# Attention: the products on the batch in front of it, issued in parts of three or four matmuls

### What is the reference?

```python
x = x + tanh(g_xattn) * xattn(layernorm(x), ctx, Wq, bq, Wk, bk, Wv, bv, Wo, bo)
#   attn = softmax(q @ k.T * 16 ** -0.5);  o = attn @ v;  o @ Wo + bo
x = x + tanh(g_ffn) * ffn(layernorm(x), ...)
#   normed = h * rsqrt(mean(h * h) + 1e-8) * norm_weight
#   shared = relu(normed @ sw1 + sb1) @ sw2 + sb2
#   probs = sigmoid(normed @ router_w.T);  top 2 of 8;  h = relu(normed @ ew1 + eb1) @ ew2 + eb2
```

### Which lines change?

The pieces of work on the batch in front are issued in parts, each after the values of a step of its own. A WO piece is four parts of three matmuls, a TN piece two parts of two transposes; the logits and the places stay whole. The steps change too: WO in steps 2, 3, 5, 6 and 9, 10, 12, 13 (before: 2 and 9), TN in 19, 20 and 21, 22 (before: 17 and 20), the logits in 25 (24), the places in 29 (28). VectorE reads a piece in its order at the step of the last part, and normalizes after step 16 (13). The order of the matmuls within a piece and their number do not change.

```diff
-        POST_AT = [2, 9, 17, 20, 24, 28]
-        NORM_AT = 13
+        POST_PARTS = (4, 4, 2, 2, 1, 1)
+        PARTS_AT = ((2, 3, 5, 6), (9, 10, 12, 13), (19, 20), (21, 22), (25,), (29,))
+        POST_AT = [steps[-1] for steps in PARTS_AT]
+        NORM_AT = 16
...
+        def part_slot(b, s):
+
+            return next(((i, steps.index(s)) for i, steps in enumerate(PARTS_AT) if b > 0 and s in steps), None)
...
+            WO_TERMS = [(a, b, k) for k in range(KD) for a, b in PASSES]
+
             def post(n, i):
+                for part in range(POST_PARTS[i]):
+                    post_part(n, i, part)
+
+            def post_part(n, i, part):
                 kind, t = POST[i]
-                dst = bank()
+                dst = mb_bank(fill[0]) if part else bank()
                 if kind == WO:
-                    pe.wait_ge(on_split, KD * (n + 1))
-                    for u in range(2):
-                        cols = slice((2 * t + u) * P, (2 * t + u + 1) * P)
-                        last = product(dst[:, u * D:(u + 1) * D], lambda a, k: on_p[a][:, k, cols],
-                                       lambda a, k: wo_p[a][:, k, :])
+                    if part == 0:
+                        pe.wait_ge(on_split, KD * (n + 1))
+                    u, first_half = part // 2, part % 2 == 0
+                    cols = slice((2 * t + u) * P, (2 * t + u + 1) * P)
+                    for a, b, k in WO_TERMS[0:3] if first_half else WO_TERMS[3:6]:
+                        last = mm(dst[:, u * D:(u + 1) * D], on_p[a][:, k, cols], wo_p[b][:, k, :],
+                                  start=(a, b, k) == WO_TERMS[0], stop=(a, b, k) == WO_TERMS[-1])
...
-                last.then_inc(post_done, 1)
+                if part == POST_PARTS[i] - 1:
+                    last.then_inc(post_done, 1)
...
                         values(w, prob_3)
-                        if (i := post_slot(b, s)) is not None:
-                            post(b - 1, i)
+                        if (at := part_slot(b, s)) is not None:
+                            post_part(b - 1, *at)
```

More of the change, by code:

```diff
@@ L1835, in prep @@
                 last.then_inc(fill_done, 1)
+            WO_TERMS = [(a, b, k) for k in range(KD) for a, b in PASSES]
             def post(n, i):
+                for part in range(POST_PARTS[i]):
+                    post_part(n, i, part)
+            def post_part(n, i, part):
                 kind, t = POST[i]
-                dst = bank()
+                dst = mb_bank(fill[0]) if part else bank()
                 if kind == WO:
-                    pe.wait_ge(on_split, KD * (n + 1))
-                    for u in range(2):
-                        cols = slice((2 * t + u) * P, (2 * t + u + 1) * P)
-                        last = product(dst[:, u * D:(u + 1) * D], lambda a, k: on_p[a][:, k, cols],
-                                       lambda a, k: wo_p[a][:, k, :])
-                elif kind == TN:
[L1847 to L1852, removed]
+                    if part == 0:
[5 more added lines that the diff above has]
+                                  start=(a, b, k) == WO_TERMS[0], stop=(a, b, k) == WO_TERMS[-1])
+                elif kind == TN:
+                    if part == 0:
+                        pe.wait_ge(normed_done, n + 1)
+                    for k in range(KD):
+                        at = (part * KD + k) * P
+                        last = nc.tensor.transpose(dst[:, at:at + P],
+                                                   normed[:, n * QT + 2 * t + part, k * P:(k + 1) * P], ident[:, :])
                 elif kind == PLACES:
```

### What did one profiled run look like?

The page is one execution under the profiler, slowest core; times in us unless marked ns, Lnnn a source line. Parts: engine busy times, 40 slices in busy tenths (PEclk is TensorE's granted clock), DMA queues, the critical chain, the costliest instruction groups (busy, mean ns, idle before and its releaser), DMA issues.

```text
span 649.9 us, 13079 instructions
## 1 busy us (share of the span) xinstructions
PE 625.4 (96%) x4709; PEld 447.0 (69%) x4709; DVE 411.8 (63%) x760; ACT 526.0 (81%) x866; POOL 152.0 (23%) x183
## 2 busy tenths in 40 slices
PE   5999899999999999999999999999999999999995
PEld 4888522233333333333699999999999999989995
DVE  5998502032433334245788669878788888878785
ACT  4777699999999999999645657897988979797850
POOL 4674410001204102210421300421223121404100
PEclk9999999999999999999999999999999999999998
DMA  7999907492989494830201997868777787975084
GB/s 229 319 353 329 337 11 92 55 114 34 204 224 142 88 106 63 150 131 1 58 17 51 230 298 235 261 216 278 248 261 251 239 266 228 293 265 169 21 276 133
DMA packets 75203, 118.24 MB, mean 182 GB/s; under 512 B 11172, under 2 KB 55928, under 8 KB 73976
## 3 DMA queue, kind: packets, MB, share of 16 engines
q1 hardware_dynamic: 66912, 102.38, 58.1%
q0 software_dynamic: 4416, 13.13, 7.2%
q10 hardware_dynamic: 3800, 1.79, 1.1%
HBM read 85.75 MB, written 31.52 MB: 180 GB/s over the span
## 4 chain that ended last, share of the span: by engine, by line
PE 57%; DVE 13%; ACT 13%; DMA 7%; issue 7%; SPq 2%; POOL 1%; ACTq 0%; DVEq 0%
PE pv L1905 20%; PE sc L1870 14%; PE sc L1776 9%; DMA b_sb<-in_L_ffn_eb 5%; PE sc L2034 4%; PE pv L2034 3%; ACT h_f L1078 3%; ACT h_p L1081 3%; ACT w_p L1032 3%; DVE w_p L1489 3%; DVE h_p L1620 3%; PE mb L1776 1%; PE sc L1834 1%; DVE w_p L1494 1%; DMA w_raw<-in_L_xattn_Wv 1%
## 5 line engine op out<-in xcount | busy, mean ns | idle before, releaser
L1048 ACT ACTIVATE prob<-sc 128x1024 f32<-128x1024 f32 x172 | 169.7, 1194 | 5.8 <-PE sc L1870 3.5
L1078 ACT ACTIVATE h_f<-sc,b_sb 128x256 f32<-128x256 f32 (+1 forms) x232 | 94.2, 483 | 61.4 <-issue 22.6
L1776 PE MATMUL sc<-xt_p,w_p 128*128 128x256 f32 x1104 | 141.2, 284 | 2.4 <-DVE xt_p L1137 1.0
L1776 PEld LDWEIGHTS sc<-xt_p,w_p 128*128 128x128 f32 x1104 | 133.8, 190 | 5.5 <-DVE xt_p L1137 4.1
L1870 PEld LDWEIGHTS sc<-q_stack,k_stack 48*128 48x128 f32 x512 | 45.1, 183 | 110.6 <-ACT prob L1048 60.7
L1870 PE MATMUL sc<-q_stack,k_stack 48*128 48x512 f32 x512 | 106.4, 474 | 0.5 <-ACT prob L1048 0.4
L914 POOL DMA_INDIRECT y_tok<-y_sb,y_row x36 | 56.8, 1578 | 197.5 <-DVE y_sb L1640 193.0
L1081 ACT ACTIVATE h_p<-sc,b_sb 128x256 fp32r<-128x256 f32 (+1 forms) x232 | 95.6, 501 | 0.0
L1620 DVE TENSOR_TENSOR h_p<-h_f,h_p 128x512 fp32r<-128x512 f32 x104 | 70.5, 687 | 32.6 <-ACT h_p L1081 32.4
L1905 PE MATMUL pv<-prob,v 128*17 128x512 f32 x688 | 90.3, 598 | 0.1
L1048 ACT ACTIVATE clip<-sc 128x1024 f32<-128x1024 f32 x84 | 88.6, 1198 | 1.7 <-PE sc L1870 1.7
(11 more groups left out here) (273 smaller groups left out, 655.0 us busy)
## 6 DMA issues: line engine op xcount, KB each, us to landing
w_raw<-in_L_ffn_ew SPq DMA_DIRECT2D x42, 1024.0 KB, 6.3
k_stack<-k_rows SPq DMA_DIRECT2D x36, 256.0 KB, 11.0
k_rows<-stage_p SPq DMA_DIRECT2D x24, 256.0 KB, 4.4
q_stack<-q_rows SPq DMA_DIRECT2D x36, 128.0 KB, 11.1
y_tok<-zero_t POOLq DMA_DIRECT2D x8, 512.0 KB, 22.2
w_raw<-in_L_ffn_sw SPq DMA_DIRECT2D x4, 1024.0 KB, 7.4
y_all<-y_tok SPq DMA_DIRECT2D x8, 512.0 KB, 8.0
x_in<-slot_x SPq DMA_DIRECT2D x15, 257.0 KB, 2.8
```

The costliest lines, as they stand in the source:

```text
L1048: nc.scalar.activation(prob_3[w % 3][u % 2][:, :, :], sc[u % 3][:, :, :], ACT.Exp, scale=SCALE).then_inc(exp_done, 1)
L1078: last = nc.scalar.activation(copy[:, m % len(ms), :], src[:, m % len(ms), :], ACT.Relu, bias=b1_sb[s % 3][:, m:m + 1])
L1776: last = mm(dst, lhs(a, k), rhs(b, k), start=(i == 0), stop=(i == len(todo) - 1))
```

### How long did it take before?

| | |
|---|---|
| time, median of 3 | 652.11 us |
| the profiled execution | 651.67 us, span 649.9 us |
| TensorE busy (matmul) | 625.4 us, 96% |
| ScalarE busy | 526.0 us, 81% |
| VectorE busy | 411.8 us, 63% |
| mean granted TensorE clock | 0.997 |

### Faster or slower?

The edit cost 0.56% of the run time.

The change made the kernel slower. In comparisons on the same chip the kernel with it took 654.72 us (median of 23 runs), the kernel before 651.49 us (23 runs); the ratio is 1.0056, with a 95% interval of 1.0042 to 1.007. The profiled execution has a span of 653.1 us against 649.9 us.

A forecast was written before the change was run, and what follows sets the result against it. ScalarE was taken to pace steps at 1.84 us, with TensorE slack of 0.19 to 0.20 us. Loss per batch falling from 2.0 to about 0.9 to 1.0 us gains 3.3 us over three: 648.8 us, range 646.6 to 650.8.

The forecast's parts named there:

- The gain from spreading: In attention, WO work spread over steps uses TensorE's slack: about 1.1 us gained a batch, 3.3 us over three.
- What bounds the steps: Attention steps: ScalarE sets 1.84 us; TensorE, when behind, needs 1.64 us; a whole WO piece idles ScalarE 0.86 us.
- Four parts of about 0.40 us: On TensorE, a WO piece of 1.61 us spreads into four parts of about 0.40 us, with no matmul added.
- The sum: Per batch: 3.2 us of WO work, 2.3 us slack, 0.6 us ahead, 0.3 us wait; 0.9 to 1.0 us stays lost.
- The later TN, logits and places are small enough for the slack: Attention's later steps: these pieces fit TensorE's slack of 0.19 to 0.20 us a step; no loss counted.
- The wait around step 8 for VectorE's read of `pv`: Around step 8 the values wait for VectorE to read pv, estimated at 0.3 us.
- The way to the other side that I named: Late normalization at step 19, places delaying turning out after step 31: 1.5 us lost a batch, about 653.5 us; slower: 0.05.
- That attention's end comes through: Feed-forward starts from attention's last values by the load of the biases, so the 3.3 us gain should reach the end.

### Why was the prediction wrong?

I forecast 648.8 us (646.6 to 650.8), a gain of 3.3 us; the kernel went from 651.49 to 654.72 us. The main cause of the slowdown is where the later work was put, and not that it was split: with all pieces whole, the output projection at its old steps, and only the transposes, logits, places and normalization at the new, later steps, attention was 2.44 us longer, of the 3.40 us by which the change made it longer (by the starts of its steps in the traces). The gain from spreading, which was to outweigh such things, did not exist with four parts of three matmuls: that alone made it 0.55 us longer. Between a gain of 3.3 us and a loss of 3.40 us lie 6.7 us: 3.85 us are the spreading (3.3 not gained, 0.55 lost), 2.44 us the later work, and 0.41 us the last parts of the projection being later and the transposes being split.

- **What bounds the steps: right.** ScalarE sets 1.84 us a step; TensorE, when behind, needs 1.64 to 1.65 us; a whole projection piece of 1.60 us stalls ScalarE. Where whole pieces were put back, ScalarE again stalled six times, by 0.86 to 0.96 us.
- **"Four parts of about 0.40 us": the step that failed.** A part of three matmuls took 0.55 us. Every group put in by itself costs 0.20 us beyond its matmuls: 3, 6 and 12 matmuls cost 0.55, 0.90 and 1.60 us, or 0.20 + 0.117 each. I had divided 1.60 by four. Eight parts a batch are 4.4 us in place of 3.2, 1.2 us a batch or 3.6 us in all, which is more than the 3.3 us that I forecast. The sum had a slip besides: 3.2 us of work and 0.3 of waiting, less 2.3 of slack and 0.6 ahead, leave 0.6 us lost a batch and not 0.9 to 1.0, a gain of 4.2 us; with 4.4 us in place of 3.2 they leave 1.8 us, against the 2.0 us lost before. Split into four at the same first steps, with nothing else changed, the projection made attention 0.55 us longer. In two parts of six instead of four of three, with the rest of the change kept, attention was 1.69 us shorter than with the change, and its steps 0 to 15 were 0.30 us shorter over three batches than with the projection whole at its old steps and the rest late: a little spreading gained a little. The cost of a part stayed at 0.55 us when the parts stood behind the scores rather than behind the values.
- **What the 0.20 us is.** Inside a group, matmuls follow each other every 0.117 us though each weight load is recorded with 0.188 us: from the third matmul on, a load starts with the matmul ahead of its own. At the edges it is otherwise. The second matmul starts 0.223 us after the first, its load 0.107 us after it, and the scores' first load and matmul start 0.208 us after the last one of the group. That is 0.106 and 0.091 us beyond 0.117, and together the 0.20. Ahead of the group nothing is added: it starts 0.523 us after the last matmul of the values, as the scores do where no group stands between. So the cost sits at the edges of a group, where a load starts later than it does inside, and not ahead of the first load as one load's length that nothing hides. Why loads start later there stays open: no run changed the form of the weights or the load alone. The Trainium skill, in TensorE: Matmul & The Clock Gate, section "Step-by-step: what each phase is for", states that weight loads are pulled ahead of matmuls in flight when the row groups don't conflict or when they go to a background buffer. The trace agrees within a group (loads of 0.188 us, matmuls 0.117 us apart); at the start of a group it does not show a load pulled ahead, as the part's first load and first matmul both start at 202.34 us.
- **"The later TN, logits and places are small enough for the slack": failed too.** More than 1 us of the loss is a wait at the end. The places now stood in the last batch's step 29, where the transposes of the next stage use the same PSUM bank; TensorE waited 1.33 us for VectorE to read it. With logits and places one step earlier the wait was gone and attention 1.04 us shorter. The rest is slack left unused: TensorE can be only about 0.6 us behind before ScalarE stalls (an estimate: a step of 3.25 us in place of 1.84 stalled it by 0.86), and it cannot save up slack. With the transposes whole and moved from steps 17 and 20 to 20 and 22, steps 17 to 19 ran at ScalarE's pace with TensorE waiting part of the time, and then the work came in a heap: steps 16 to 23 took 15.28 us instead of 14.74, 1.63 us over three batches.
- **The wait around step 8 for VectorE's read of `pv`: a little small.** I put it at 0.3 us. The step was 2.05 to 2.11 us, 0.40 to 0.46 above 1.65. Of that, 0.24 us was there before the change (the step was 1.89 us). The other 0.2 is VectorE's order: it read the projection and took the statistics (1.87 us) right ahead of the turning out. With the projection's read moved away from there the step was 1.89 us.
- **The way to the other side that I named**, a normalization too late for the transposes of step 19 and places that hold up VectorE's turning out after step 31, had the right engine and the wrong places. The transposes of step 19 did not wait for the normalization (the four steps with two transposes each took 2.01 to 2.02 us alike), and the turning out after step 31 was not late (the step was 1.89 us, as before). Slower came by the places after all, but through the bank that another piece wanted in the same step. That its 653.5 us (its terms give 653.3) lies near the measured 654.72 is luck: it kept the gain of 3.3 us and lost 4.5 us by waits that did not come.
- **That attention's end comes through: right.** The last values started 3.4 us later and the span grew by 3.2 us.

### What carries over to other kernels?

A piece of matmuls split into parts is not work divided by the number of parts: find the cost of a group from two sizes of group in the trace (here 0.20 us + 0.117 us a matmul) before spreading it, and take the largest part that the work ahead can absorb. Here six matmuls a part did better than three. Place filler work where the slack is, and early: here slack that passed ahead of it was lost, since ScalarE could run only about 0.6 us on the scores that were ready. And when a piece moves by a step, look at what else uses its buffer in the new step, and what its reader's engine has to do next.

### What did the runs show of the hardware?

A group of matmuls whose weights have another form than those around it cost TensorE 0.20 us beyond 0.117 us for each 128x128 by 256 fp32r matmul. Three sizes of group (3, 6 and 12) lie on one line, and the cost was the same behind f32 matmuls of 17 columns and behind fp32r ones of 48 rows. About half of it stood between the group's first and second matmul, the other half behind its last. Transposes of 128x128 in f32, of which there are two sizes only, fit the same form: the step grew by 0.37 us for two and 0.58 us for four, which would be 0.16 us for the group and 0.105 us each. This cost is in no busy time: TensorE was busy for 96% of the span in both traces. All of this was at a granted clock of 1.00.
